# Attention on one core: other places in the plan for the stack transfers and the slot-table fills

**Profile.** One profiled execution on the slowest core, in us unless ns is written; L12 is line 12 of the kernel. 1 busy time (PEld: TensorE's weight loads), 2 busy tenths in 40 slices (PEclk: granted clock), 3 DMA queues, 4 the chain that ended last, 5 costly groups with the idle time before them and its releaser, 6 DMA issues. The chain is left out here.

```text
span 4687.3 us, 66895 instructions
## 1 busy us (share of the span) xinstructions
PE 3990.6 (85%) x23448; PEld 2726.8 (58%) x23448; DVE 3275.9 (70%) x8604; ACT 1470.9 (31%) x2404; POOL 2042.9 (44%) x1669
## 2 busy tenths in 40 slices
PE   4798898898897699588849999999999999655698
PEld 2343443443443566366637888888888888544565
DVE  4576676677673401489859999999999999586410
ACT  1565565565565411244410111111111111013411
POOL 2112112112111522111128888888888888411522
PEclk7899999999998599799879999999999999876599
DMA  4523323223222532144352322332232232265432
GB/s 106 136 60 78 82 62 80 78 70 76 67 58 73 165 101 99 59 161 161 152 162 30 40 40 34 39 40 36 37 40 38 35 40 34 83 198 179 144 121 76
DMA packets 495630, 394.81 MB, mean 84 GB/s; under 512 B 298634, under 2 KB 457637, under 8 KB 489184
## 3 DMA queue, kind: packets, MB, share of 16 engines
q1 hardware_dynamic: 483040, 365.68, 31.8%
q0 software_dynamic: 12288, 25.28, 1.6%
HBM read 230.52 MB, written 167.97 MB: 85 GB/s over the span
## 5 line engine op out<-in xcount | busy, mean ns | idle before, releaser
L745 DVE TENSOR_REDUCE at_neg_max<-at_slot 128x1 f32<-128x512 f32 (+3 forms) x1216 | 747.7, 655 | 379.0 <-PE at_slot L537 376.1
L667 ACT ACTIVATE at_prob<-at_slot 128x512 f32<-128x512 f32 (+1 forms) x1216 | 633.5, 577 | 479.0 <-PE at_slot L557 478.1
L1609 PE MATMUL sc_added<-sc_outer,sc_ident 128*128 128x128 f32 x4096 | 586.1, 286 | 72.6 <-POOL sc_outer L1445 57.2
L1576 ACT ACTIVATE sc_seen<-sc_state 128x512 f32<-128x512 f32 x256 | 152.9, 597 | 1478.1 <-DVE sc_decayed L1525 1454.8
L1609 PEld LDWEIGHTS sc_added<-sc_outer,sc_ident 128*128 128x128 f32 x4096 | 497.0, 191 | 202.9 <-DVE sc_state L1557 109.7
L1458 POOL TENSOR_TENSOR sc_terms<-sc_seen,sc_pack 128x1024 f32<-128x1024 f32 (+2 forms) x288 | 604.7, 2140 | 13.7 <-PE sc_ps_o L1631 13.7
L1631 PE MATMUL sc_ps_o<-sc_terms,sc_ident 128*128 128x256 f32 x2048 | 608.3, 381 | 2.1 <-POOL sc_terms L1458 2.1
L384 POOL TENSOR_SCALAR_AFFINE_SELECT at_prob<-at_prob 128x512 f32<-128x512 f32 x256 | 162.9, 636 | 1014.0 <-ACT at_prob L667 1013.8
L557 PE MATMUL at_slot<-at_q_stack,at_k_stack 99*128 99x512 bf16 (+3 forms) x1536 | 459.7, 335 | 132.3 <-DMA at_q_stack<-at_max_rows 119.8
L537 PE MATMUL at_slot<-at_k_stack,at_q_stack 96*128 96x512 bf16 (+3 forms) x1536 | 465.9, 339 | 23.7 <-DMA at_k_stack<-parts 22.1
L1445 POOL TENSOR_TENSOR sc_outer<-sc_pack 128x2048 f32<-128x2048 f32 x128 | 467.3, 3673 | 5.0
(11 more groups left out here) (244 smaller groups left out, 6217.8 us busy)
## 6 DMA issues: line engine op xcount, KB each, us to landing
packed<-pr_pack SPq DMA_DIRECT2D x16, 3072.0 KB, 13.4
sc_pack<-packed SPq DMA_DIRECT2D x512, 96.0 KB, 3.7
parts<-at_parts SPq DMA_DIRECT2D x96, 256.0 KB
f_up_w<-in_ffn_wi SPq DMA_DIRECT2D x16, 1024.0 KB
f_down_w<-in_ffn_wo SPq DMA_DIRECT2D x16, 1024.0 KB
at_q_stack<-parts SPq DMA_DIRECT2D x32, 384.0 KB
at_k_stack<-parts SPq DMA_DIRECT2D x32, 384.0 KB
slots<-at_no_row SPq DMA_DIRECT2D x2, 4128.0 KB, 33.9
```

The costliest lines, as they stand in the source:

```text
L667: act.activation(prob[:, first:first + n, q1 - tiles * P:q1], ps[:, 0:n * tiles * P].rearrange("p (n k) -> p n k", n=n), ACT.Exp)\
L745: dve.tensor_reduce(neg_max[:, chunk, qt, h:h + n], ps[:, 0:n * tiles * P].rearrange("p (n k) -> p n k", n=n), AX.X, ALU.max, negate=True) ...
L1609: pe.matmul(added[h][:, 0:HALF], ident[:], outer[m % 2][:, 2 * n + s, h * HALF:(h + 1) * HALF], start=(s == 0), stop=False)
```

**Old kernel.**

| what | value |
|---|---|
| median time | 4658.03 us |
| the profiled execution's own time / its span | 4689.02 us / 4687.3 us |
| TensorE busy | 3990.6 us, 85% |
| VectorE busy | 3275.9 us, 70% |
| ScalarE busy | 1470.9 us, 31% |
| GpSimd busy | 2042.9 us, 44% |
| mean granted TensorE clock | 0.911 |
| fills of the slot tables | 2 transfers of 4128.0 KB, 33.9 us from issue to landing (median) |
| attention, 300 to 1300 us: TensorE / VectorE / ScalarE busy | 889.75 / 692.98 / 591.68 of 1000 us |
| the same stretch: granted clock, share of the DMA engines | 0.96, 0.28 |

**Computes.**

```python
qkv = _layernorm(x) @ w_attn + b_attn
q, k, v = heads(split(qkv))                       # (8, 16, 1024, 16)
scores = einsum('bhqd,bhkd->bhqk', q, k) / 4      # causal mask
attn = softmax(scores)
out = einsum('bhqk,bhkd->bhqd', attn, v)
x = x + merge(out) @ w_proj + b_proj
```

**Modification.** In the opening of the plan, two stacks instead of one are loaded before the padding, the stack of group 2 is loaded behind `turn_max` of group 0, and that of group 3 behind weights job 26 of batch 0. In the later batches the first stack of the next batch goes from job 60 to job 64 of the batch; `turn_max` of group 2 is at job 62, as before. The fills of the two slot tables go from the opening to jobs 26 and 64 of the last batch, one at each.

```diff
         if n == 1:
-            plan.append(("load_stack", (0, 0)))
-    plan += [*[("pad", q) for q in range(GROUPS)], *[("load_stack", (0, q)) for q in range(1, GROUPS)],
-             ("load_x", 1), *ahead[:OF_GROUP], ("max_parts", (0, 0)), ("turn_max", (0, 0)), *quarters("project_v", 0),
-             ("clear", 0), ("load_kept", 0), *ahead[OF_GROUP:OF_GROUP + LEAD]]
+            plan += [("load_stack", (0, 0)), ("load_stack", (0, 1))]
+    plan += [*[("pad", q) for q in range(GROUPS)], ("load_x", 1), *ahead[:OF_GROUP], ("max_parts", (0, 0)),
+             ("turn_max", (0, 0)), ("load_stack", (0, 2)), *quarters("project_v", 0), ("load_kept", 0),
+             *ahead[OF_GROUP:OF_GROUP + LEAD]]
...
         put(end + 38, ("store_out", (b, 1)))
+        if b == 0:
+            put(26, ("load_stack", (0, 3)))
+        if b + 1 == BATCH:
+            put(first + 26, ("clear", 0))
+            put(first + 64, ("clear", 1))
...
-            for q, at in enumerate((first + 60, first + 2 * OF_GROUP + 3, first + 3 * OF_GROUP + 3, end + 1)):
+            for q, at in enumerate((first + 64, first + 2 * OF_GROUP + 3, first + 3 * OF_GROUP + 3, end + 1)):
                 put(at, ("load_stack", (b + 1, q)))
...
-            def clear_slots():
+            def clear_slots(n):
                 sp.wait_ge(no_row_made, 1 + 2)
                 sp.nop(nofuse=True)
-                for dram in slots_drams:
-                    sp.dma_start(dram.rearrange("(p r) c -> p r c", p=P),
-                                 no_row[:].unsqueeze(1).broadcast_to([P, KEPT // P, ROW])).then_inc(slots_cleared, 16)
+                sp.dma_start(slots_drams[n].rearrange("(p r) c -> p r c", p=P),
+                             no_row[:].unsqueeze(1).broadcast_to([P, KEPT // P, ROW])).then_inc(slots_cleared, 16)
...
                 elif stage == "clear":
-                    clear_slots()
+                    clear_slots(what)
```

**Predicted.** The prediction took TensorE to set the pace in attention, outside its waits for the maxima. Its sum was 4658 - 120 - 12 + 6 = 4532 us, range 4516 to 4560.

**After the run.** Run time went down by 2.7%.

After the change the kernel takes 4533.42 us (median of 4 runs, 4530.99 to 4533.91). Before, it takes 4657.50 us in the same comparison (4 runs, 4654.28 to 4659.24). The ratio is 0.9733, with a 95% interval of 0.9718 to 0.9747: 124.1 us faster. The profiled execution after has a span of 4532.2 us.

The account below looks back on a forecast made before the run.

Parts of the forecast that it names:

- The stalls: In attention, all eight TensorE waits for the maxima, the longest 25.0 us, were taken as removed: -120 us.
- Slow restarts: After each of the eight attention stalls, some 3.5 us at half speed, so another 1.5 us each: -12 us.
- New costs: Stacks and stores meeting group 3's maxima earlier, and a 4 MB fill ahead of last-batch transfers: +6 us in all.
- The strongest way to the other side: Group 3's maxima pushed back, returning seven stalls, and fills holding the last batch 35 us: about 4670 us; slower had chance 0.02.

**Why the prediction was right, and by which terms.**

**The main cause.** In the kernel before, the transfer of the turned maxima (24 KB, needed soon) stood behind stacks of 1.5 MB each (needed much later), first in SyncE's list of transfers and then in its queue. In batch 1 the maxima were ready at 371.8 us, SyncE issued them at 377.0, behind the stack, and TensorE resumed at 397.1. TensorE waited for it once at the start and once in each of seven batches, 116.3 us and 119.8 us in two profiles of the same kernel. The change exchanges the two, and the trace after it has no such wait. With nothing but the next batch's first stack put one place ahead of the maxima again, seven stalls of 96.1 us in all came back and the kernel took 4634.4 us, 101.0 us over the kernel after. With the stack directly behind the maxima it took 4535.8 us, as after the change, though in batch 0 of the two traces the stack was issued within 0.7 us of the same time (172.40 and 173.06 us). What counts is the order of the two transfers, not when the stack is issued. The Trainium skill, "DMA: Bandwidth & Descriptors", section "Queues, rings and completion order", says that each DMA engine takes the descriptors of one ring in order. The trace agrees: in batch 1 TensorE resumed 20.1 us after maxima that were issued 3.4 us behind the start of a stack.

**The stalls, predicted at 120 us.** The prediction took all eight waits of TensorE for the maxima as removed, 25.0 us at the start and about 13.5 us in each of seven batches. Right in mechanism and close in size. The opening, with its four stacks put back alone, costs 18.4 us in the medians and shows one stall of 22.4 us; why the median shows less than the stall stays open. The 25.0 us came from a profile that was 31 us over its median, and the second profile of the same kernel has 21.0. In both, TensorE resumed at 127.7 to 127.8 us, 21.3 us after the issue of the maxima. TensorE only came to this wait 4 us earlier in the first, with a granted clock of 1.00 instead of 0.51 over 84 to 92 us.

**Slow restarts, predicted at 12 us.** The prediction added 1.5 us for each of eight stalls, as TensorE restarts at the lower clock. In the batches this came out: six of them got 89.6 us shorter while their stalls were 81.1 us, so 1.4 us each are left beside the stall. The granted clock is 0.50 in the stall of batch 1 and 1.00 over the same place after the change, and a matmul of 512 columns took 0.38 us just before the stall and 0.63 us just behind it. That the whole 1.4 us are the clock is a reading. In the opening the term did not show: with the four stacks put back alone, the attention stage got 22.7 us longer, with a stall of 22.4 us in it. In all, the attention stage lost 127.2 us by the second profile of the kernel before, 10.9 us more than the 116.3 us of its stalls.

**New costs, predicted at 6 us.** The prediction allowed this for the maxima of group 3, which meet the queued stacks earlier, and for the fills in the last batch. The term was mis-sized: nothing of it was found at the places named. The maxima of group 3 cause no wait in any batch. The last batch, which now holds both fills, takes 1357.3 - 1239.7 = 117.6 us from its first store to the end of the stage; without the fills it took 1484.5 - 1366.4 = 118.1 us in the second profile of the kernel before, and 117.5 us in the kernel after with the fills put back in the opening. The medians of the single undoings of the two moves of stacks, 101.0 and 18.4 us, make 119.4 of the 124.1 us. What moving the fills is worth stays open: with them back in the opening the kernel took 8.9 us more, but only 1.3 us of waiting for the maxima shows in its trace, and the intervals of the two ratios overlap.

**The sum.** It came out at 4532 against 4533.4 us, and that it came so close is in part luck: a stall taken 4 us too long was set against costs of 6 us that did not come. By the second profile of the kernel before, the attention stage gives 1484.5 - 1357.3 = 127.2 us, and the stages behind it take 4656.9 - 1484.5 = 3172.4 us before and 4532.2 - 1357.3 = 3174.9 us after. These 2.5 us are within what differs from execution to execution: the same stages took 3166.4 us in the kernel with the stack one place ahead of the maxima.

**The strongest way to the other side**, some 4670 us, had the maxima of group 3 held as those of group 2 were, and the fills holding the last batch by 35 us. Neither happened. The queue drained soon enough: in the kernel before, the DMA engines were busy 10% of the time over 400 to 410 us, 17 us after the second stack was issued.

**What to carry to other kernels.**

Where one engine issues small urgent transfers and large early ones in one queue, look at the pair of issue rows that ends a stall: if the urgent one stands a few microseconds behind a large one, exchange them before anything else. In the batches here this gave back the whole stall and 1.4 us more for each. A position in the plan mattered here by which side of the urgent transfer it was on: one place made 98.6 us. A stall that ends with a transfer also hides what the engine gained or lost just before it, so compare where stalls end, and not only how long they are. Check the profiled execution's own time against the median before a sum is built on its rows.

**What the runs showed of the hardware.**

The same kernel ran its routing phase in 141.8 us in one profiled execution and in 128.7 us in another. These are the gate matmuls of the phase in the two profiles of the kernel before (busy us, mean ns, then idle before), first the slow one:

```profile
L973 PE MATMUL f_ps_gate<-f_gate_scaled,f_turned 128*128 128x8 f32 x256 | 50.8, 341 | 8.6 <-issue 5.1 <-ACT f_turned L1003 3.5
```

```profile
L973 PE MATMUL f_ps_gate<-f_gate_scaled,f_turned 128*128 128x8 f32 x256 | 40.4, 299 | 8.2 <-ACT f_turned L1003 8.2
```

The granted clock differs with them. The 60 us of the phase from its 20th microsecond on, again the slow execution first:

```profile
1509.00:1569.00 60.00, 49.28 (x279) 47.80 (x278) 44.86 (x214) 43.33 (x69) 28.81 (x32) 0.56 0.82 260
```

```profile
1504.00:1564.00 60.00, 51.83 (x328) 50.18 (x327) 52.80 (x252) 50.64 (x81) 33.88 (x38) 0.64 0.91 291
```

Between the levels of 1.2 and 2.4 GHz, TensorE stood at the lower one for more of the time in the slow execution, and did 279 instead of 328 matmuls in the same 60 us. Whether the clock is the cause of the slow phase or follows from it was not tried. Both mixtures of that profile were slow, the second, from its first loads to the end of the span, by 398.2 - 385.7 = 12.5 us against the second profile. With the 13.1 us of the first routing phase and an attention stage 5.1 us longer, this accounts for the 30.4 us between the two profiles.
